# Residual of batch 6 left in PSUM beside that of batch 7, and the end of each regular step in another order

## The edit

The up projection of batch 6 goes to `ps_l0`, so PE can transpose its x3 there without waiting for `ps_y`; its residual and output bias are made by PE in `ps_y`, and that of batch 7 in `ps_p[0]`. The copy by ACT and the addition by POOL for batch 6 are gone. In all steps PE now does `x3_to_tm`, `score_rows`, `transpose_probs`, as it did before in step 6 only. Two additions of one column in `block_maxima` become one of two columns. The hand-written drain is reordered on PE, DVE and ACT.

```diff
-        residual_last = ps_l0
+        y_bank = [ps_v if b == LAST else ps_l0 if b == LAST - 1 else ps_y for b in range(BATCHES)]
+        residuals = {LAST - 1: ps_y, LAST: ps_p[0]}
...
             def x3_to_tm(b):
                 if b == LAST:
                     pe.wait_ge(vtm_ready, all_of(b))
+                elif b == LAST - 1:
+                    pe.wait_ge(nmask_ready, all_of(LAST, TB))
                 elif b > 0:
                     pe.wait_ge(ntm_ready, all_of(b - 1, TB))
...
-            def last_residual_to_tm():
-                pe.wait_ge(nmask_ready, all_of(LAST, TB))
+            def residual_to_tm(b):
+                if b == LAST:
+                    pe.wait_ge(x3fm_ready, all_of(b, TB * CH))
+                else:
+                    pe.wait_ge(ntm_ready, all_of(b - 1, TB))
                 for k in range(CH):
                     for s in range(TB):
-                        nc.tensor.matmul(residual_last[...], x3_fm[LAST][...], ident[:, :], is_transpose=True, ...)
+                        nc.tensor.matmul(residuals[b][...], x3_fm[b][...], ident[:, :], is_transpose=True, ...)
-            def last_residual_bias():
+            def residual_bias(b):
+                pe.wait_ge(gc_in[b], 16)
                 for s in range(TB):
-                    mm = nc.tensor.matmul(residual_last[:, s * DIM:(s + 1) * DIM], ones[0:1, :], gc_sb[LAST][0:1, DIM:2 * DIM], ...)
+                    mm = nc.tensor.matmul(residuals[b][:, s * DIM:(s + 1) * DIM], ones[0:1, :], gc_sb[b][0:1, DIM:2 * DIM], ...)
...
             def adapter_up(b):
                 pe.wait_ge(z_ready, all_of(b))
-                if b < LAST:
+                if b < LAST - 1:
                     pe.wait_ge(x3tm_ready, all_of(b))
...
-                if b == LAST - 1:
+                if C:
                     x3_to_tm(b - 2)
-                    score_rows(b)
+                score_rows(b)
+                if B:
                     transpose_probs(b - 1)
-                else:
-                    if B:
-                        transpose_probs(b - 1)
-                    if C:
-                        x3_to_tm(b - 2)
-                    score_rows(b)
...                                                   # PE, drain
             adapter_down(LAST - 1)
+            x3_to_tm(LAST - 1)
             transpose_probs(LAST)
-            x3_to_tm(LAST - 1)
+            adapter_up(LAST - 1)
             pool(LAST)
-            adapter_up(LAST - 1)
+            residual_to_tm(LAST - 1)
+            residual_bias(LAST - 1)
             adapter_down(LAST)
             x3_to_tm(LAST)
-            last_residual_to_tm()
+            residual_to_tm(LAST)
             adapter_up(LAST)
-            last_residual_bias()
+            residual_bias(LAST)
...                                                   # DVE, block_maxima
-                for j in range(TB):
-                    nc.vector.tensor_scalar(nbmax_o[b][:, j:j + 1], nbmax[b][:, j:j + 1], mask_b[b][:, FLAG + j:FLAG + j + 1], None,
-                                            ALU.add).then_inc(nbmax_o_ready, 1)
+                nc.vector.tensor_tensor(nbmax_o[b][:, :], nbmax[b][:, :], mask_b[b][:, FLAG:FLAG + TB], ALU.add).then_inc(nbmax_o_ready, 1)
...                                                   # DVE, drain
             row_sums_inverse(LAST)
+            row_denominators(LAST)
+            dve.wait_ge(rdenom_ready, all_of(LAST))
+            normalise_probs(LAST, [0])
+            bottleneck_bias(LAST - 1)
+            normalise_weights(LAST)
+            normalise_probs(LAST, [1])
             y_shift(LAST - 2)
-            row_denominators(LAST)
-            normalise_weights(LAST)
-            normalise_probs(LAST)
-            bottleneck_bias(LAST - 1)
-            x3(LAST)
             y_stats(LAST - 1)
             y_mean_var(LAST - 1)
             y_var_eps(LAST - 1)
-            bottleneck_bias(LAST)
+            x3(LAST)
             for s in range(TB):
                 centre(LAST - 1, s)
+            bottleneck_bias(LAST)
...                                                   # ACT, drain
             other_exps(LAST)
-            y_normalise(LAST - 2)
             bottleneck_relu(LAST - 1)
             copy_probs(LAST)
-            copy_x3(LAST - 1)
+            y_normalise(LAST - 2)
             own_rows(LAST)
...                                                   # POOL, drain
             scale(LAST - 2)
-            output_residual(LAST - 1)
+            y_rstd(LAST - 1)
             output_sum(LAST - 2)
-            y_rstd(LAST - 1)
```

More of the change, by code:

```diff
@@ L132, in build @@
         scores = [ps_l0[:, 0:SEQ] if b == LAST else ps_sd[:, 0:SEQ] for b in range(BATCHES)]
-        y_blocks = [[(ps_v if b == LAST else ps_y)[:, s * n:s * n + DIM] for s in range(TB)]
+        y_bank = [ps_v if b == LAST else ps_l0 if b == LAST - 1 else ps_y for b in range(BATCHES)]
+        y_blocks = [[y_bank[b][:, s * n:s * n + DIM] for s in range(TB)]
                     for b, n in ((b, 512 if b == LAST else DIM) for b in range(BATCHES))]
-        residual_last = ps_l0
+        residuals = {LAST - 1: ps_y, LAST: ps_p[0]}
         down = ps_sd[:, 0:SEQ + 1]
@@ L171, in build @@
         up_done = sem("up_done")
-        last_residual_done = sem("last_residual_done")
+        residual_done = sem("residual_done")
         x1_ready = sem("x1_ready")
@@ L379, in x3_to_tm @@
                     mm.then_inc(x3t_done, 1)
-            def last_residual_to_tm():
-                pe.wait_ge(nmask_ready, all_of(LAST, TB))
+            def residual_to_tm(b):
[3 more added lines that the diff above has]
+                    pe.wait_ge(ntm_ready, all_of(b - 1, TB))
                 for k in range(CH):
                     for s in range(TB):
-                        nc.tensor.matmul(residual_last[:, s * DIM + k * P:s * DIM + (k + 1) * P], x3_fm[LAST][:, k, s * P:(s + 1) * P],
+                        nc.tensor.matmul(residuals[b][:, s * DIM + k * P:s * DIM + (k + 1) * P], x3_fm[b][:, k, s * P:(s + 1) * P],
                                          ident[:, :], is_transpose=True, start=(k == 0 and s == 0), stop=False, skip_group_check=True)
-            def last_residual_bias():
-                pe.wait_ge(gc_in[LAST], 16)
+            def residual_bias(b):
+                pe.wait_ge(gc_in[b], 16)
                 for s in range(TB):
-                    mm = nc.tensor.matmul(residual_last[:, s * DIM:(s + 1) * DIM], ones[0:1, :], gc_sb[LAST][0:1, DIM:2 * DIM],
+                    mm = nc.tensor.matmul(residuals[b][:, s * DIM:(s + 1) * DIM], ones[0:1, :], gc_sb[b][0:1, DIM:2 * DIM],
                                           start=False, stop=True, skip_group_check=True)
-                mm.then_inc(last_residual_done, 1)
+                mm.then_inc(residual_done, 1)
             def adapter_up(b):
                 pe.wait_ge(z_ready, all_of(b))
-                if b < LAST:
+                if b < LAST - 1:
                     pe.wait_ge(x3tm_ready, all_of(b))
@@ L480, in block_maxima @@
                 dve.wait_ge(nbmax_ready, all_of(b))
-                for j in range(TB):
-                    nc.vector.tensor_scalar(nbmax_o[b][:, j:j + 1], nbmax[b][:, j:j + 1], mask_b[b][:, FLAG + j:FLAG + j + 1], None,
-                                            ALU.add).then_inc(nbmax_o_ready, 1)
+                nc.vector.tensor_tensor(nbmax_o[b][:, :], nbmax[b][:, :], mask_b[b][:, FLAG:FLAG + TB], ALU.add).then_inc(nbmax_o_ready, 1)
             def row_maxima(b):
-                dve.wait_ge(nbmax_o_ready, all_of(b, TB))
+                dve.wait_ge(nbmax_o_ready, all_of(b))
                 for j in range(TB):
@@ L510, in normalise_weights, with normalise_probs @@
                 nc.vector.tensor_tensor(wother_n[b][:, :], rdenom, wother[b][:, :], ALU.mult).then_inc(wothern_ready, 1)
-            def normalise_probs(b):
-                for j in range(TB):
+            def normalise_probs(b, blocks=range(TB)):
+                for j in blocks:
                     nc.vector.scalar_tensor_tensor(prob_n[b][:, j, :], prob[b][:, j, :], rdenom[:, j:j + 1], ident_ps,
@@ L561, in vector_out @@
                 dve.wait_ge(rstd_ready, all_of(b) + (s if b == LAST else 0))
[L562 to L565, removed]
+                dve.wait_ge(residual_done, b - LAST + 2)
                 nc.vector.scalar_tensor_tensor(out_dve[b][:, s, :], centred[b][:, s, :], rstd[b][:, s:s + 1],
-                                               residual_last[:, s * DIM:(s + 1) * DIM] if b == LAST else x3c[b][:, s, :],
+                                               residuals[b][:, s * DIM:(s + 1) * DIM],
                                                ALU.mult, ALU.add).then_inc(vector_out_ready, 1)
```

## What the kernel has to compute

```python
x = x + x @ W0[i0] + b0                                   # layer 0
s = tanh(x @ W1 + b1) @ v                                 # layer 1: one score per token
p = softmax(where(mask[i1], s[:, None, :], -1e30))        # mask: prefix, postfix or all but itself
x = x + (p @ x) / count(mask)
x = x + x @ W2[i2].T + b2                                 # layer 2
z = relu(x @ Wd[i3] + bd)                                 # layer 3: bottleneck of 128
y = x + z @ Wu[i3] + bu
x = x + (y - mean(y)) * rsqrt(var(y) + 1e-5) * g[i3] + b[i3]
```

## Baseline

| what | before |
|---|---|
| median of the timed runs | 83.9 us |
| profiled execution, and its span | 83.76 us, 82.0 us |
| PE busy | 73.5 us, 90% of the span |
| DVE busy | 56.3 us, 69% |
| ACT busy | 43.1 us, 53% |
| POOL busy | 45.1 us, 55% |
| PE busy from 44 to 52 us | 8.00 of 8.00 us |
| PE, DVE busy from 75 to 80 us | 2.39, 4.55 of 5.00 us |
| mean granted clock of TensorE | 0.993 of full speed |

### One profiled run, no edit

The page is one execution under the profiler, slowest core; times in us unless marked ns, Lnnn a source line. Parts: engine busy times, 40 slices in busy tenths (PEclk is TensorE's granted clock), DMA queues, the critical chain, the costliest instruction groups (busy, mean ns, idle before and its releaser), DMA issues.

```text
span 82.0 us, 1618 instructions
## 1 busy us (share of the span) xinstructions
PE 73.5 (90%) x384; PEld 58.4 (71%) x384; DVE 56.3 (69%) x266; ACT 43.1 (53%) x133; POOL 45.1 (55%) x98
## 2 busy tenths in 40 slices
PE   4999999997999999999999999997999965999800
PEld 4998877774858896888697879774888752767400
DVE  0100535959387879787977896799996999269980
ACT  0000065436826791979097829767986992942000
POOL 6520418643100368597769627966985548697220
PEclk9999999999999999999999999999999999999997
DMA  0788999995897999995000300030030000301412
GB/s 0 246 266 211 327 335 395 404 386 117 291 334 183 351 395 403 394 353 197 0 0 8 128 0 0 7 121 4 0 128 0 0 0 8 128 0 64 172 57 90
DMA packets 7098, 13.34 MB, mean 163 GB/s; under 512 B 802, under 2 KB 1058, under 8 KB 7090
## 3 DMA queue, kind: packets, MB, share of 16 engines
q1 hardware_dynamic: 5776, 10.73, 37.5%
q10 hardware_dynamic: 1314, 2.52, 9.3%
HBM read 11.13 MB, written 2.11 MB: 161 GB/s over the span
## 4 chain that ended last, share of the span: by engine, by line
PE 65%; DVE 19%; ACT 9%; issue 3%; POOL 0%; DVEq 0%; ACTq 0%; POOLq 0%
PE ps_v L314 17%; PE ps_l L303 13%; PE ps_p L355 7%; PE ps_y L405 6%; PE ps_y L400 5%; PE ps_sd L365 5%; PE ps_y L376 4%; DVE x_fm L521 3%; DVE centred L556 2%; PE ps_y L303 2%; ACT prob L692 2%; PE ps_t L344 2%; PE ps_t L341 2%; DVE stats L532 2%; ACT own L708 2%
## 5 line engine op out<-in xcount | busy, mean ns | idle before, releaser
L314 PE MATMUL ps_v<-wt_sb,x_fm 128*128 128x320 f32 x64 | 19.5, 435 | 0.3 <-ACT v_tm L681 0.3
L850 POOL TENSOR_TENSOR x3c<-x_tm,gc_sb 128x256 f32<-128x256 f32 x14 | 9.9, 729 | 7.5 <-DMA gc_sb<-table_dram 6.1
L314 PEld LDWEIGHTS ps_v<-wt_sb,x_fm 128*128 128x128 f32 x64 | 11.2, 190 | 3.7 <-POOL wt_sb L838 0.5
L863 POOL TENSOR_TENSOR scaled<-n_tm,gc_sb 128x256 f32<-128x256 f32 x12 | 8.5, 731 | 7.2 <-ACT n_tm L722 7.2
L521 DVE SCALAR_TENSOR_TENSOR x_fm<-ps_t,ps_p,own 128x128 f32<-128x128 f32 x32 | 9.2, 349 | 3.6 <-ACT own L708 3.6
L303 PE MATMUL ps_l<-x_fm,w_sb 128*128 128x256 f32 x48 | 11.4, 381 | 0.0
L365 PE MATMUL ps_sd<-x_fm,wt_sb 128*128 128x257 f32 x32 | 9.1, 406 | 1.0 <-DVE x_fm L521 0.9
L303 PEld LDWEIGHTS ps_l<-x_fm,w_sb 128*128 128x128 f32 x48 | 9.0, 190 | 1.3
L838 POOL TENSOR_TENSOR wt_sb<-wt_sb,ident 128x256 f32<-128x256 f32 x8 | 6.0, 748 | 6.6 <-DMA wt_sb<-w_dram 6.5
L355 PE MATMUL ps_p<-prob_t,v_tm 128*128 128x129 f32 x64 | 9.0, 284 | 0.0
L871 POOL TENSOR_TENSOR out_tm<-scaled,x3c 128x256 f32<-128x256 f32 x12 | 8.5, 728 | 0.0
(11 more groups left out here) (85 smaller groups left out, 135.7 us busy)
## 6 DMA issues: line engine op xcount, KB each, us to landing
wt_sb<-w_dram SPq DMA_DIRECT2D x8, 257.5 KB, 6.4
w_sb<-w_dram SPq DMA_DIRECT2D x8, 257.0 KB, 5.0
gc_sb<-table_dram SPq DMA_DIRECT2D x8, 256.0 KB, 7.1
wt_sb<-w_dram SPq DMA_DIRECT2D x5, 321.0 KB, 5.0
out_dram<-out_tm SPq DMA_DIRECT2D x6, 256.0 KB, 2.0
x_fm<-xT_dram ACTq DMA_DIRECT2D x4, 256.0 KB, 5.1
wt_sb<-w_dram ACTq DMA_DIRECT2D x3, 321.0 KB, 5.6
x_fm<-xT_dram SPq DMA_DIRECT2D x3, 256.0 KB, 5.0
```

Source lines behind the costliest of these rows:

```text
L314: mm = nc.tensor.matmul(ps_v[:, s * 512:s * 512 + V_COLS], x1_fm[b][:, k, s * P:(s + 1) * P], wt_sb[b][:, k * V_COLS:(k + 1) * V_COLS], st ...
L850: nc.gpsimd.tensor_tensor(x3c[b][:, s, :], x3_tm[b][:, s, :], gc_sb[b][:, DIM:2 * DIM], ALU.add).then_inc(x3c_ready, 1)
L863: nc.gpsimd.tensor_tensor(scaled[b][:, s, :], n_tm[b][:, s, :], gc_sb[b][:, 0:DIM], ALU.mult).then_inc(scaled_ready, 1)
```

## On the chip

Slower: a run takes 1.0% more time than it did.

| | before | after |
|---|---|---|
| median | 84.01 us (83.88 to 84.20, 5 runs) | 85.03 us (84.78 to 85.51, 5 runs) |
| profiled execution, and its span | 83.76 us, 82.0 us | 85.03 us, 83.3 us |

The ratio is 1.010 with a 95% interval of 1.0073 to 1.0128: the change makes the kernel slower by about 1.0 us. Forecast were 83.7 us and a range to 84.2 us.

The account below looks back on a forecast made before the run. The prediction took PE, which never stops, to bound the regular steps and DVE the drain's end, with PE its limit after the change. Its sum was 83.9 + 0.2 - 0.4 = 83.7 us, range 83.2 to 84.2 us.

Parts of the forecast that it names:

- The tie: Regular steps: transposed x3 copied by about 52.3 us, PE busy with values to 52.36 us; 0.05 us on each of four steps.
- it can only open a wait: Regular steps: PE never stops, so a new order that takes no PE time away gains nothing; 0.2 us lost in all.
- The drain: Statistics of batch 6 move into DVE's 2.21 us idle time, PE becomes the limit, statistics of batch 7 0.4 us earlier.
- Two terms of the sum: Drain, on PE: pooling of batch 7, 1.16 us, then residual of batch 6 with its bias, 1.12 us at most.
- The merged addition: Regular steps, on DVE: the merged addition shortens work that nothing waits for; no size was given.
- The strongest way to slower: Bias matmuls delay batch 7's down projection 1.12 us, DVE gains nothing, copy delays PE 0.1 us in four steps: 84.3 us; slower 0.23.

## Looking back

### Why the prediction was wrong

The forecast was 83.7 us, from 0.2 us lost in the regular steps and 0.4 us gained in the drain. Measured were 85.03 us against 84.01 us, and the regular steps lost 1.14 us, not 0.2 us. The stretches named here are read from the chain of waits of one profile of each kernel: from the first product to the first values of step 3, from there to the end of the up projection in step 6 (the regular steps), and from there to the last output (the drain).

**The main cause.** In the regular steps PE now transposes the probabilities last, and ACT, which works in program order, copies these probabilities first and the transposed x3 second. The up projection of the next step waits for that second copy. Four up projections went from 0.86 or 0.88 us to 1.06 to 1.08 us, 0.2 us each and 0.8 us in all. With the old order put back alone the kernel took 84.06 us, and with the new order put alone into the kernel before it took 85.32 us against 84.12 us. With the new order kept and only the two copies on ACT exchanged it took 84.19 us, and the up projections were back at 0.86 to 0.88 us; that is what shows the queue on ACT to be the cause.

**The tie was seen, and its price mis-sized.** The prediction named this wait, put the end of the copy level with the end of PE's work in between, and charged 0.05 us a step "with weight loads held back by the wait". This term is the step that failed. The place was about right: the copy ends 0.19 us before the values end, and the weight load behind it starts 0.07 us before. The price was not 0.05 but 0.20 us a step. The load stood 0.43 us ahead of the end of the values before the change and 0.07 us after it. The same four products took 0.93 us behind a load that was 0.21 us ahead and 0.87 us behind one that was 0.27 us ahead, so 0.27 us were enough and the missing 0.20 us were lost in full. By that estimate a load that starts just as the products before it end would cost some 0.27 us, more than the 0.19 us that it takes. The Trainium skill says in "TensorE: Matmul & The Clock Gate", section "Step-by-step: what each phase is for", that TensorE pulls a weight load ahead of matmuls in flight; by that rule a wait counts from the load, and the trace agrees with it by the 0.43 us.

**A second wait was missed.** The prediction said of the new order that "it can only open a wait", and followed that up for one wait alone. The transposed x3 now stands right behind layer 0, without the transposed probabilities (0.44 us of PE) ahead of it, and it waits for the normalised y of the batch before, since both use the same PSUM tile. ACT ends that at 51.10 us in step 5 and layer 0 ends at 51.28 us; the weight load starts only 0.12 us ahead, against 0.28 us before the change. Three times the transposed x3 took 0.53 to 0.61 us in place of 0.44 us, 0.36 us in all, and it still took 0.53 to 0.60 us when the copies were exchanged. It went back to 0.44 us when the old order was put back. That ACT's normalisation is what it waits for is the profile's reading; no kernel removed this wait alone. The 0.8 and 0.36 us make up the 1.14 us that the regular steps lost.

**The drain: the mechanism right, the gain nearly so, in part by luck.** The prediction moved the statistics of batch 6 into DVE's idle time and took PE as the new limit, for 0.4 us. DVE indeed waits 0.47 us for PE now. With the new drain alone the kernel took 83.88 us against 84.12 us, a ratio of 0.9964 (0.9935 to 0.9993), and its stretch after the last regular step is 0.31 us shorter (25.76 against 26.07 us). Two terms of the sum were off and nearly cancelled: the pooling of batch 7 held PE for 0.89 us and not 1.16 us, and the residual of batch 6 with its bias for 0.44 and 1.05 us, not "1.12 us at most", which was the length of the bias products alone. In the changed kernel only 0.15 us of the gain are left.

**The merged addition was not free.** The prediction said that it shortens work nothing waits for. Both halves fail. In step 0 the chain runs through it, and up to step 3 the kernels that have it are 0.32 to 0.36 us faster. In the drain it took 0.54 us where the two it replaces took 0.35 us, and two kernels that differ in nothing else are 0.16 us apart there (25.92 against 25.76 us); that is the part of the gain that is missing.

**The range.** The strongest way to slower was priced at 84.3 us, with 0.1 us a step for the late copy and no gain in the drain; the time came out 0.7 us above even that. The range ended at 84.2 us, below this rival, and allowed neither for 0.20 us a step nor for a second wait. What is not resolved is the last part of the difference: the chains give 0.67 us from the first product on (73.72 against 73.05 us), the medians 1.02 us. In all six profiled executions the time is the start of the first product, the chain from there to the last output, and another 4.45 to 4.50 us, so what is left over lies ahead of the first product. The first product started at 6.26 and 6.50 us in the two kernels with the old drain and at 6.56 to 6.90 us in the four with the new one. One profile of each kernel can't say whether that is chance.

### What to carry to other kernels

When an engine that never idles gets a new order, list for each instruction that moves what it waits for and how far ahead that was ready, in both directions, and count the slack on TensorE from the first weight load, not from the first product: here a load that started 0.07 us before the products ahead of it ended cost 0.20 us, and one 0.27 us ahead cost nothing. If the producer's order changes, change the consumer's with it; here the copies on ScalarE kept the order of the old PE list, and exchanging two lines gave back 0.8 us. An addition merged to save an instruction can become slower in another place if its kind of operands changes: here it went from 0.35 to 0.54 us in the drain.

### What the runs showed of the hardware that had not been expected

The same addition of two columns on DVE, both inputs in SBUF, took 0.16 us in some steps and up to 0.75 us in others; as two operations with a per-partition scalar it took 0.20 to 0.22 us each in all 16 cases of the kernel before, and in all 16 of the kernel with the new drain alone. Each long one lies beside an addition or product of POOL. The timeline of the changed kernel with the old order, in the drain:

```profile
64.96 1.42 POOL L855 TENSOR_TENSOR x3c<-x_tm,gc_sb 128x256 f32<-128x256 f32 x2 [0.65 <-ACT x_tm L723]
...
65.17 0.53 DVE L491 TENSOR_TENSOR nbmax_o<-nbmax,mask_b 128x2 f32<-128x2 f32 x1
```

POOL's 1.42 us are two operations of 0.73 us that overlap a little, so the first ends at 65.69 us, and the addition on DVE ends at 65.70 us. In the kernel with the new drain alone DVE starts its two additions at 65.65 us, 0.22 us into the same work of POOL, and they take 0.34 us as in the other steps:

```profile
65.43 1.41 POOL L857 TENSOR_TENSOR x3c<-x_tm,gc_sb 128x256 f32<-128x256 f32 x2 [0.97 <-ACT x_tm L725]
...
65.65 0.34 DVE L492 TENSOR_SCALAR nbmax_o<-nbmax,mask_b 128x1 f32<-128x1 f32 x2
```

The Trainium skill says in "SBUF — State Buffer", section "Who interferes with whom", that a DVE instruction with two SBUF inputs contends with a GpSimd instruction that reads SBUF, and that the one that comes second is blocked until the first ends. This trace agrees, with 65.70 us for the end of the addition beside 65.69 us for that of POOL's first operation.
